# An eight-core four-layer transformer kernel on Trainium2: the order of the opening on four engines

## The chip, the cores and the metric

The kernel runs on the 8 cores of one Trainium2 chip, as one program that every core executes on its own share of the batch. No core waits for another. The metric is the device time of the slowest core in microseconds (us). An execution is timed as a whole; the profile of one execution also gives the span of each core, from its first to its last instruction.

## The reference, cut to what matters

The input x has 4 sequences of 512 tokens with 512 features. Four layers follow each other, each added to x: attention with position slopes, a feed-forward layer with quantised weights, a second attention, the feed-forward layer again. The change lies in the first attention, ahead of its scores:

```
h   = layernorm(x)                                  # no gain, no bias
qkv = clip(h @ Wqkv.T, -8, 8);  q, k, v = split(qkv)
q   = layernorm(q) * q_ln_w + q_ln_b                # over all 512 features
k   = layernorm(k) * k_ln_w + k_ln_b
s   = q_h @ k_h.T / 4 + slope_h * (key_pos - query_pos)   # 32 heads of 16, causal
out = softmax(s) @ v_h  ->  @ Wout.T
```

## The kernel before, in words

Two cores share a sequence. One (`SHORT`, the even cores) works on the first three tiles of 128 tokens, the other (`LONG`, the odd cores) on all four, since its last tile looks back at every key. Five engines run programs written out by hand; the order of the code of an engine is the order in which it works, and semaphores (`wait_ge`, `then_inc`) hold it back where it needs another engine.

Numbers are split into a rounded part and a rest, so that TensorE multiplies three times: x high by weights high, x high by weights rest, x rest by weights high. One projection of one tile is a unit (12 products of 128x512). The units come in the order `PROJECTIONS`: keys of every tile, queries of every tile, values of every tile. The text calls them K0 to K3, Q0 to Q3, V0 to V3 on a LONG core. The opening, ahead of the loop over heads, goes like this:

- SP issues the loads: three tiles of x, the key weights in four pieces, the fourth tile, the query and the value weights (1 MB each), five broadcasts over 128 partitions (the gains and biases of the two norms, 256 KB each, and the slopes), then small tables of the feed-forward layer once x has been transposed.
- ScalarE rounds the weights (`weight_first`), reads the units out of PSUM into `late` (`evacuate`), and writes the rounded normalised q and k (`high`).
- VectorE subtracts the rests of the key and query weights (`weights_rest`), clips a pair of units and takes its mean and variance (`clip_and_stats`), and normalises a pair (`normalise_qk`): a first half for each unit (subtract the mean, multiply by the gain) that needs the broadcasts, and a second half (multiply by the root, add the bias) that needs the root `u_rstd`.
- GpSimd makes masks and constants, then the columns with positions and slopes that ride along in q and k (they need all five broadcasts), the roots of the variances (a power of -1/2, one for each pair), the rests of the value weights (`weight_rest`), and the rests of q and k (`low`) but for those of the last two units, which VectorE takes.
- TensorE projects unit after unit through five PSUM banks, sends 52 filler transpositions of the identity (`keep_warm`) in four groups between waits, and then starts the loop over pairs of heads with `turn_k(0)`.

In the trace, `late_a` holds the projected units, `qkv_lo` the rests of the weights and later the transposed heads, `qkv_lo_or_heads` the weights as loaded, `stats_a` the statistics and roots, `gains_and_biases_a` and `slopes_a` the broadcasts, `wide` the keys and `qp_a` the queries with their extra columns. L1157 to L1166 are the clip and statistics, L1176 and L1183 the two halves of the norm, L1266 the rests on VectorE, L1363 those on GpSimd, L1418 to L1429 the position columns, L1442 the root, L640 a low, L1012 the reading out of a unit, L1021 a high, L1091 the rounding of weights, L771 the projection products, L778 the transpositions of k and q for the scores, L245 the fillers.

## Time and profile before

| what | us |
|---|---|
| median of 3 runs | 394.23 (393.52 to 395.01) |
| the profiled execution | 394.8 |
| its span, core 7 (four tiles) | 391.9 |
| spans of the other cores | 382.6 to 389.5 |
| busy on core 7: TensorE products, VectorE, ScalarE, GpSimd | 357.1, 222.6, 210.2, 78.7 |

The busy times are sums over a program whose stages have different limits; which engine sets the time in the opening is read from the stretch itself. The loop over heads begins on core 7 at 59.87 us, when TensorE transposes the first keys.

### The profile page before, as it was taken

Reading aid. Unit: us, or ns where it says so; the run is one execution under the profiler, and the core shown is the slowest. Engines: PE = TensorE matmul, PEld = TensorE weight load, DVE = VectorE, ACT = ScalarE, POOL = GpSimd, SP = SyncE. Lnnn points to the kernel's source line nnn.
Section 4 is the critical chain, followed back from the end, with each engine's and each line's share of the span. In section 5 each row is a group of like instructions: output and inputs, shape, how many; then the busy total and the mean of one; then the engine's idle time right before and its main releaser. Section 6 shows DMA issues by size and latency. Waiting matters only on the chain.

```text
span 391.9 us, 7087 instructions; the slowest of 8 cores (382.6 to 391.9 us)
## 1 busy us (share of the span) xinstructions
PE 357.1 (91%) x2632; PEld 241.5 (62%) x2632; DVE 222.6 (57%) x620; ACT 210.2 (54%) x428; POOL 78.7 (20%) x97
## 2 busy tenths in 40 slices
PE   5899967999999998999999999998899999998894
PEld 5667755655565554445556565586688766665782
DVE  3576796989868774007454163548133554533684
ACT  5463336777877876415554343425142766652762
POOL 4339572000000200002433330014590000000000
PEclk9999999999999997899999999999999999999999
DMA  6982003000000049800399620000302000074431
GB/s 182 285 161 12 0 2 108 0 3 2 2 2 0 22 122 238 145 2 0 91 343 315 161 65 2 1 0 2 107 31 77 2 2 3 4 207 65 137 101 35
DMA packets 30328, 29.73 MB, mean 76 GB/s; under 512 B 9744, under 2 KB 20496, under 8 KB 30032
## 3 DMA queue, kind: packets, MB, share of 16 engines
q1 hardware_dynamic: 30288, 29.21, 28.7%
q8 instruction: 24, 0.39, 0.4%
q14 instruction: 16, 0.13, 0.1%
HBM read 28.08 MB, written 1.11 MB: 75 GB/s over the span
## 4 chain that ended last, share of the span: by engine, by line
PE 45%; issue 19%; DVE 11%; ACT 7%; DMA 6%; POOL 5%; SPq 3%; PEldq 1%; PEld 1%; POOLq 0%; DVEq 0%
PE banks L1638 10%; PE banks L1667 6%; PE banks L778 5%; PE banks L863 5%; DMA slopes_a<-in_alibi_slopes 4%; PE banks L826 4%; PE banks L892 3%; DVE banks L1202 3%; PE banks L842 2%; DVE late_a L1183 2%; PE banks L1632 2%; PE banks L810 2%; PE banks L1655 2%; ACT qkv_or_probs L1042 2%; PE banks L1643 2%
## 5 line engine op out<-in xcount | busy, mean ns | idle before, releaser
L1042 ACT ACTIVATE qkv_or_probs<-banks 128x512 f32<-128x512 f32 x128 | 62.5, 543 | 16.1 <-PE banks L826 15.1
L1202 DVE CUSTOM_DVE_ANT_0 banks<-banks,tri_a 128x512 f32<-128x512 f32 (+3 forms) x128 | 59.4, 519 | 17.9 <-PE banks L842 17.5
L245 PE MATMUL banks<-ident 128*128 128x128 f32 x257 | 36.2, 286 | 8.1 <-POOL ident L1376 4.6
L771 PE MATMUL banks<-qkv_hi,x_wide_parts 128*128 128x512 f32 x152 | 39.3, 394 | 3.9 <-ACT x_wide_parts L339 1.5
L1638 PE MATMUL banks<-x_parts,gate_up_codes 128*128 128x512 f16 (+1 forms) x176 | 41.8, 380 | 0.0
L245 PEld LDWEIGHTS banks<-ident 128*128 128x128 f32 x257 | 29.9, 146 | 11.2 <-POOL ident L1376 4.6
L771 PEld LDWEIGHTS banks<-qkv_hi,x_wide_parts 128*128 128x128 f32 x152 | 28.1, 188 | 11.0 <-issue 3.6
L826 PE MATMUL banks<-qkv_lo 64*128 64x128 f32 (+3 forms) x256 | 33.3, 338 | 0.0
L1026 ACT ACTIVATE qkv_lo<-banks 128x512 fp32r<-128x512 f32 x32 | 19.2, 600 | 22.6 <-PE banks L778 22.6
L297 POOL TENSOR_TENSOR norm_stats<-norm_stats,minus_half 128x1 f32<-128x1 f32 x13 | 7.2, 555 | 119.3 <-DVE norm_stats L292 119.3
L1202 DVE CUSTOM_DVE_ANT_0 banks<-banks,tri_b 128x512 f32<-128x512 f32 x32 | 21.6, 716 | 15.1 <-PE banks L842 15.1
L1638 PEld LDWEIGHTS banks<-x_parts,gate_up_codes 128*128 128x128 f16 (+1 forms) x176 | 16.1, 100 | 20.9 <-issue 5.0
L842 PE MATMUL banks<-qkv_lo 64*128 64x512 f32 (+3 forms) x160 | 27.5, 375 | 0.8 <-DVE qp_a L1202 0.7
L1869 DVE SCALAR_TENSOR_TENSOR hid_first<-banks,scale_gu,hid_first 128x512 f32<-128x512 f32 (+1 forms) x11 | 8.3, 750 | 29.0 <-PE banks L1643 29.0
L778 PE MATMUL banks<-ident,qp_a 128*128 128x128 f32 x128 | 21.5, 293 | 3.4 <-DVE qp_a L1202 1.8
L1558 POOL TENSOR_SCALAR dn_first<-wide 128x512 fp32r<-128x512 int32 (+1 forms) x11 | 17.5, 1590 | 29.7 <-DMA wide<-in_down_q_t 26.3
L771 PE MATMUL banks<-qkv_lo,x_wide_parts 128*128 128x512 f32 x76 | 21.8, 399 | 1.2 <-POOL qkv_lo L1363 0.9
L778 PE MATMUL banks<-ident,wide 128*128 128x128 f32 x128 | 21.3, 290 | 1.7 <-ACT qkv_lo L1035 1.3
L826 PEld LDWEIGHTS banks<-qkv_lo 64*128 64x128 f32 x256 | 19.4, 188 | 5.3 <-issue 0.2
L863 PE MATMUL banks<-qkv_or_probs,late_a 128*32 128x512 f32 (+3 forms) x256 | 22.3, 469 | 0.0
L778 PEld LDWEIGHTS banks<-ident,qp_a 128*128 128x128 f32 x128 | 14.8, 148 | 10.4 <-issue 7.1
L778 PEld LDWEIGHTS banks<-ident,wide 128*128 128x128 f32 x128 | 13.8, 143 | 8.3 <-issue 3.7
(218 smaller groups left out, 690.1 us busy)
## 6 DMA issues: line engine op xcount, KB each, us to landing
wide<-in_down_q_t SPq DMA_DIRECT2D x20, 256.0 KB, 4.4
wide<-gate_up_b_parts SPq DMA_DIRECT2D x8, 352.0 KB, 7.4
wide<-in_gate_q_t SPq DMA_DIRECT2D x10, 256.0 KB, 5.3
wide<-in_up_q_t SPq DMA_DIRECT2D x10, 256.0 KB, 5.7
qkv_lo_or_heads<-in_Wqkv_t SPq DMA_DIRECT2D x2, 1024.0 KB, 10.2
x<-in_x SPq DMA_DIRECT2D x4, 256.0 KB, 4.0
qkv_lo_or_heads<-in_Wqkv_t SPq DMA_DIRECT2D x4, 256.0 KB, 4.0
late_a<-in_Wout_t SPq DMA_DIRECT2D x1, 1024.0 KB, 5.2
```

Source lines behind the costliest of these rows:

```text
L245: pe.transpose(dst[:, 0:P], ident[:], ident[:])
L771: t = pe.matmul(dst, wide_parts[:, part, k, i * P:(i + 1) * P], ws[:, o, k, :], start=(part == 0 and ws is qkv_hi and k == 0), stop=(part ...
L778: t = pe.transpose(dst[:, i * P:(i + 1) * P], src[:, i, 2 * p:2 * p + 2, :].rearrange("p h d -> p (h d)"), ident[:])
L826: t = pe.matmul(room(("T", head_unit(turned, part, h)))[:, o:o + w], k_t[hs, turned % K_RING, j * P:(j + 1) * P], q2[hs, turned % 2, QW - ...
L842: t = pe.matmul(room(("S", head_unit(p, part, h)))[:, o:o + w], q1[hs, p % 2, i * P:(i + 1) * P], k_t[hs, p % K_RING, 0:w], start=(at == 0 ...
L863: t = pe.matmul(PV_BANK[h * HW:(h + 1) * HW, QW - w:QW], v_aug[:, j, 4 * n + h, :], probs[:, ring, h % 2, scores.column[j]:scores.column[j ...
L1026: act.activation(k_t[:, p % K_RING, 0:KEYS * P], turn_room("k", p)[:, 0:KEYS * P], ACT.Copy, scale=HD ** -0.5).then_inc(k_ready, 1)
L1042: act.activation(probs[:, p % PROB_RING, h, o:o + w], room(("T", head_unit(p, part, h)))[:, 0:w], ACT.Exp).then_inc(p_ready, 1)
L1202: t = dve.tensor_tensor_reduce(out=src[:, o:o + w], in0=src[:, o:o + w], in1=tri[:, S - w:], scale=-1.0, scalar=BIG, op0=ALU.add, op1=ALU. ...
L1558: engine.tensor_scalar(dn[0:w, c, :], w_ring[0:w, c % RING, 2, :], -Q_ZERO, None, ALU.add)\
L1638: pe.matmul(dst[0:w, 0:W], gu[:, c, g, k, 0:w], xs[:, k, 0:W], start=(k == 0 and xs is x_hi), stop=False)
L1667: t = pe.matmul(bank[i][:], hs[0:w, s, i * P:(i + 1) * P], dn[0:w, c, :], start=(c == 0 and hs is h_hi), stop=False)
```

## The change

Four engines get another order in the opening, and one piece of work moves from GpSimd to VectorE.

- SP: the query and the value weights are loaded in four pieces each, and the five broadcasts are issued ahead of the value weights.
- ScalarE: reads out the first four units, rounds the value weights as they arrive, writes the highs of the first pair, reads out all other key and query units, then writes the other highs.
- VectorE: the query weights' rests come ahead of the first clip; the first pair is normalised right behind its statistics; then the second clip, the value weights' rests, the other clips, and the other norms in a row.
- GpSimd: the root of the first pair comes ahead of the position columns, that of the second behind them, the last two roots behind the first two lows. The value rests are gone from it.

```diff
@@ SP
+                    def load_weights(o):
+                        g = KINDS[o]
+                        for k in range(NK):
+                            sp.dma_start(qkv_raw[:, o, k, :], rows(a["Wqkv_t"])[:, k, g * D:(g + 1) * D])\
+                                .then_inc(qkv_in[o][k], 16)
+
                     if not is_b:
-                        for k in range(NK):
-                            sp.dma_start(qkv_raw[:, 0, k, :], rows(a["Wqkv_t"])[:, k, D:2 * D]).then_inc(qkv_in[0][k], 16)
+                        load_weights(0)
                         for i in range(SHORT.rows, share.rows):
                             load_x(sp, i)
-                        for o in (1, 2):
-                            g = KINDS[o]
-                            sp.dma_start(qkv_raw[:, o], rows(a["Wqkv_t"])[:, :, g * D:(g + 1) * D]).then_inc(qkv_in[o][0], 16)
+                        load_weights(1)
                     for dst, src in broadcasts:
                         sp.dma_start(dst, bcast(src)).then_inc(rows_in, 16)
+                    if not is_b:
+                        load_weights(2)
@@ ScalarE
                         for k in range(NK):
                             weight_first(1, k)
-                        for m in range(QK // 2 + 1):
-                            if m < QK // 2:
-                                evacuate(2 * m)
-                                evacuate(2 * m + 1)
-                            if m == 0:
-                                for k in range(NK):
-                                    weight_first(2, k)
-                            if m >= 1:
-                                high(2 * m - 2)
-                                high(2 * m - 1)
+                        for u in range(4):
+                            evacuate(u)
+                        for k in range(NK):
+                            weight_first(2, k)
+                        for u in range(2):
+                            high(u)
+                        for u in range(4, QK):
+                            evacuate(u)
+                        for u in range(2, QK):
+                            high(u)
                         for u in range(QK, UNITS - 2):
                             evacuate(u)
@@ VectorE
-                        for m in range(QK // 2 + 1):
-                            if m < QK // 2:
-                                clip_and_stats(m)
-                            if m == 0:
-                                weights_rest(1)
-                            if m >= 1:
-                                normalise_qk(m - 1)
+                        weights_rest(1)
+                        clip_and_stats(0)
+                        normalise_qk(0)
+                        clip_and_stats(1)
+                        weights_rest(2)
+                        for m in range(2, QK // 2):
+                            clip_and_stats(m)
+                        for m in range(1, QK // 2):
+                            normalise_qk(m)
                         for u in (QK - 2, QK - 1):
                             low(dve, u, last_qk_ready)
@@ GpSimd
-                    def weight_rest(o):
-                        for k in range(NK):
-                            pool.wait_ge(qkv_h, o * NK + k + 1)
-                            pool.tensor_tensor(qkv_lo[:, o, k, :], qkv_raw[:, o, k, :], qkv_hi[:, o, k, :].bitcast(F32),
-                                               ALU.subtract).then_inc(qkv_l[o], 1)
+                    def position_columns():
...
+                        pool.wait_ge(rows_in, 16 * len(broadcasts))
...
+                    def invert_pair(m):
+                        pool.wait_ge(u_eps, m + 1)
+                        pool.tensor_tensor(u_rstd[:, 2 * m:2 * m + 2], u_var[:, 2 * m:2 * m + 2], minus_half[:, 0:2],
+                                           ALU.pow).then_inc(u_inv, 1)
...
+                        invert_pair(0)
+                        position_columns()
+                        invert_pair(1)
+                    pool.wait_ge(columns_set, 4 if is_b else 11)
                     pool.sem_inc(setup_done, 1)
 
                     if not is_b:
-                        for m in range(QK // 2 + 1):
-                            if m >= 2:
-                                low(pool, 2 * m - 4)
-                            if m < QK // 2:
-                                pool.wait_ge(u_eps, m + 1)
-                                pool.tensor_tensor(u_rstd[:, 2 * m:2 * m + 2], u_var[:, 2 * m:2 * m + 2], minus_half[:, 0:2],
-                                                   ALU.pow).then_inc(u_inv, 1)
-                            if m >= 2:
-                                low(pool, 2 * m - 3)
-                            if m == 1:
-                                weight_rest(2)
+                        for u in range(2):
+                            low(pool, u)
+                        for m in range(2, QK // 2):
+                            invert_pair(m)
+                        for u in range(2, QK - 2):
+                            low(pool, u)
```

The body of `position_columns` is that of before, word for word. The order of two engines of a LONG core, at the places where the work moves:

VectorE before, from the end of the first pair's statistics to the end of its norm (`qkv_lo<-qkv_lo_or_heads,qkv_hi` is a rest of the weights, `gains_and_biases_a` marks the halves of a norm):

```order
L1166 TENSOR_SCALAR stats_a<-stats_a 128x2 [waits projection_bn_aggr]
L1266 TENSOR_TENSOR qkv_lo<-qkv_lo_or_heads,qkv_hi 128x512 [waits qkv_hi] x4
L1157 TENSOR_SCALAR late_a<-late_a 128x512 [waits projection_read] x2
L1161 BN_STATS stats_a<-late_a 128x6 [waits projection_clipped] x2
L1164 BN_AGGR stats_a<-stats_a 128x2 [waits projection_bn_stats] x2
L1166 TENSOR_SCALAR stats_a<-stats_a 128x2 [waits projection_bn_aggr]
L1176 SCALAR_TENSOR_TENSOR late_a<-late_a,stats_a,gains_and_biases_a 128x512 [waits broadcasts_loaded]
L1176 SCALAR_TENSOR_TENSOR late_a<-late_a,stats_a,gains_and_biases_a 128x512
L1183 SCALAR_TENSOR_TENSOR late_a<-late_a,stats_a,gains_and_biases_a 128x512 [waits qk_centred,projection_rstd]
L1183 SCALAR_TENSOR_TENSOR late_a<-late_a,stats_a,gains_and_biases_a 128x512 [waits qk_centred]
```

VectorE in the changed kernel, from the same place to the value weights' rests:

```order
L1169 TENSOR_SCALAR stats_a<-stats_a 128x2 [waits projection_bn_aggr]
L1179 SCALAR_TENSOR_TENSOR late_a<-late_a,stats_a,gains_and_biases_a 128x512 [waits broadcasts_loaded]
L1179 SCALAR_TENSOR_TENSOR late_a<-late_a,stats_a,gains_and_biases_a 128x512
L1186 SCALAR_TENSOR_TENSOR late_a<-late_a,stats_a,gains_and_biases_a 128x512 [waits qk_centred,projection_rstd]
L1186 SCALAR_TENSOR_TENSOR late_a<-late_a,stats_a,gains_and_biases_a 128x512 [waits qk_centred]
L1160 TENSOR_SCALAR late_a<-late_a 128x512 [waits projection_read] x2
L1164 BN_STATS stats_a<-late_a 128x6 [waits projection_clipped] x2
L1167 BN_AGGR stats_a<-stats_a 128x2 [waits projection_bn_stats] x2
L1169 TENSOR_SCALAR stats_a<-stats_a 128x2 [waits projection_bn_aggr]
L1269 TENSOR_TENSOR qkv_lo<-qkv_lo_or_heads,qkv_hi 128x512 [waits qkv_hi] x4
```

The query rests have moved ahead of the piece shown, the second pair's clip behind the first norm, and the value rests are new at the end of the piece.

GpSimd before, from the position numbers to the first lows:

```order
L1412 IOTA stats_a 128x4
L1418 COPY wide<-stats_a 128x128
L1419 COPY wide<-stats_a 128x128
L1420 CAST qp_a<-slopes_a 128x128
L1422 TENSOR_TENSOR slope_times_pos_a<-slopes_a,stats_a 128x128
L1425 CAST qp_a<-slope_times_pos_a 128x128
L1426 TENSOR_TENSOR qp_a<-slopes_a,qp_a 128x128
L1429 TENSOR_TENSOR qp_a<-slope_times_pos_a,qp_a 128x128
L1442 TENSOR_TENSOR stats_a<-stats_a,minus_half 128x2 x2
L1363 TENSOR_TENSOR qkv_lo<-qkv_lo_or_heads,qkv_hi 128x512 x4
L640 TENSOR_TENSOR wide<-late_a,wide 128x32x16
```

GpSimd in the changed kernel (L1391 is the root, L639 a low):

```order
L1391 TENSOR_TENSOR stats_a<-stats_a,minus_half 128x2
L1367 IOTA stats_a 128x4
L1369 IOTA stats_a 128x4
L1375 COPY wide<-stats_a 128x128
L1376 COPY wide<-stats_a 128x128
L1377 CAST qp_a<-slopes_a 128x128
L1379 TENSOR_TENSOR slope_times_pos_a<-slopes_a,stats_a 128x128
L1382 CAST qp_a<-slope_times_pos_a 128x128
L1383 TENSOR_TENSOR qp_a<-slopes_a,qp_a 128x128
L1386 TENSOR_TENSOR qp_a<-slope_times_pos_a,qp_a 128x128
L1391 TENSOR_TENSOR stats_a<-stats_a,minus_half 128x2
L639 TENSOR_TENSOR wide<-late_a,wide 128x32x16 x2
```

One root stands ahead of the columns now, and the four subtractions of value weights between the roots and the lows are gone.

## Rows read from the trace of the kernel before

**Rows 1.** Cores: span and mean granted TensorE clock.

```profile
core 0: 387.3 us, clock 0.981
core 1: 389.5 us, clock 0.990
core 7: 391.9 us, clock 0.986
```

**Rows 2.** The page, core 7: GB/s in 40 equal slices of 9.8 us.

```profile
GB/s 182 285 161 12 0 2 108 0 3 2 2 2 0 22 122 238 145 2 0 91 343 315 161 65 2 1 0 2 107 31 77 2 2 3 4 207 65 137 101 35
```

**Rows 3.** Chain of waits, core 7, opening: start us, us, what.

```profile
5.83 0.43 SPq L681
...
11.24 17.34 DMA slopes_a<-in_alibi_slopes
...
44.28 2.00 ACT wide L1021 x2
46.28 0.97 ACT late_a L1012 x2
...
59.87 0.65 PE banks L778 x4
```

**Rows 4.** Loads of the first 60 us, core 7: KB each, median us to landing.

```profile
qkv_lo_or_heads<-in_Wqkv_t SPq DMA_DIRECT2D x2, 1024.0 KB, 10.2
```

**Rows 5.** VectorE in order of time, core 7: start us, busy us, instructions.

```profile
24.55 2.49 DVE L1266 TENSOR_TENSOR qkv_lo<-qkv_lo_or_heads,qkv_hi 128x512 fp32r<-128x512 f32 x4
26.95 0.75 DVE L1157 TENSOR_SCALAR late_a<-late_a 128x512 f32<-128x512 f32 x2
...
29.23 1.66 DVE L1176 SCALAR_TENSOR_TENSOR late_a<-late_a,stats_a,gains_and_biases_a 128x512 f32<-128x512 f32 x2
...
37.11 2.50 DVE L1157 TENSOR_SCALAR late_a<-late_a 128x512 f32<-128x512 f32 x2 [1.60 <-ACT late_a L1012]
...
41.13 1.41 DVE L1176 SCALAR_TENSOR_TENSOR late_a<-late_a,stats_a,gains_and_biases_a 128x512 f32<-128x512 f32 x2
...
50.55 2.43 DVE L1183 SCALAR_TENSOR_TENSOR late_a<-late_a,stats_a,gains_and_biases_a 128x512 f32<-128x512 f32 x2
...
55.25 2.42 DVE L1183 SCALAR_TENSOR_TENSOR late_a<-late_a,stats_a,gains_and_biases_a 128x512 f32<-128x512 f32 x2
```

**Rows 6.** GpSimd in order of time, core 7.

```profile
28.72 0.41 POOL L1418 COPY wide<-stats_a 128x128 f32<-128x128 f32 x1 [6.15 <-DMA slopes_a<-in_alibi_slopes]
...
32.32 1.37 POOL L1442 TENSOR_TENSOR stats_a<-stats_a,minus_half 128x2 f32<-128x2 f32 x2 [0.21 <-POOL qp_a L1429]
33.64 5.68 POOL L1363 TENSOR_TENSOR qkv_lo<-qkv_lo_or_heads,qkv_hi 128x512 fp32r<-128x512 f32 x4
...
50.48 1.29 POOL L640 TENSOR_TENSOR wide<-late_a,wide 128x512 f32<-128x512 f32 x1
```

**Rows 7.** TensorE in order of time, core 7.

```profile
25.29 2.30 PE L771 MATMUL banks<-qkv_lo,x_wide_parts 128*128 128x512 f32 x4
...
39.38 0.50 PE L771 MATMUL banks<-qkv_lo,x_wide_parts 128*128 128x512 f32 x1 [0.91 <-POOL qkv_lo L1363]
...
41.55 1.07 PE L771 MATMUL banks<-qkv_lo,x_wide_parts 128*128 128x512 f32 x4
...
46.90 1.17 PE L771 MATMUL banks<-qkv_hi,x_wide_parts 128*128 128x512 f32 x4 [0.65 <-ACT late_a L1012]
...
49.74 2.34 PE L245 MATMUL banks<-ident 128*128 128x128 f32 x20
```

**Rows 8.** TensorE in order of time, core 0.

```profile
36.25 0.50 PE L771 MATMUL banks<-qkv_lo,x_wide_parts 128*128 128x512 f32 x1 [1.58 <-POOL qkv_lo L1363]
...
41.16 3.62 PE L771 MATMUL banks<-qkv_hi,x_wide_parts 128*128 128x512 f32 x8
...
49.50 5.84 PE L245 MATMUL banks<-ident 128*128 128x128 f32 x52
```

**Rows 9.** Core 0, a stretch: engines' busy us (instructions), granted clock, DMA.

```profile
41.00:46.00 5.00, 5.00 (x14) 3.90 (x14) 4.97 (x9) 0.55 (x1) 3.31 (x3) 0.57 0.00 0
```

More of the change, by code:

```diff
@@ L465, in attention @@
                 x_in = [sem(f"x_loaded_{i}") for i in range(NT)]
-                qkv_in = [[sem(f"key_weights_loaded_{k}") for k in range(NK)], [sem("query_weights_loaded")],
-                          [sem("value_weights_loaded")]]
+                qkv_in = [[sem(f"{kind}_weights_loaded_{k}") for k in range(NK)] for kind in ("key", "query", "value")]
                 a_in = sem("low_a_loaded")
@@ L1359, in gpsimd @@
                 def gpsimd(pool):
-                    def weight_rest(o):
-                        for k in range(NK):
-                            pool.wait_ge(qkv_h, o * NK + k + 1)
-                            pool.tensor_tensor(qkv_lo[:, o, k, :], qkv_raw[:, o, k, :], qkv_hi[:, o, k, :].bitcast(F32),
-                                               ALU.subtract).then_inc(qkv_l[o], 1)
+                    def position_columns():
+                        pool.iota(pos, pattern=[[P * UNSCALE, NT]], base=0, channel_multiplier=UNSCALE,
+                                  allow_small_or_imprecise_dtypes=True).then_inc(pos_step, 1)
+                        pool.iota(neg_pos, pattern=[[-P, NT]], base=0, channel_multiplier=-1,
+                                  allow_small_or_imprecise_dtypes=True).then_inc(pos_step, 1)
+                        pool.wait_ge(pos_step, 2)
+                        pool.wait_ge(columns_set, 4)
+                        pool.wait_ge(rows_in, 16 * len(broadcasts))
+                        shape = [P, NT, H]
+                        pool.tensor_copy(kp[:, :, :, AUX], pos.unsqueeze(2).to_broadcast(shape)).then_inc(columns_set, 1)
+                        pool.tensor_copy(kp[:, :, :, AUX + 1], pos.unsqueeze(2).to_broadcast(shape)).then_inc(columns_set, 1)
+                        pool.tensor_copy(qp[:, :, :, AUX].bitcast(F32R), slopes.unsqueeze(1).to_broadcast(shape))\
+                            .then_inc(columns_set, 1)
+                        pool.tensor_tensor(slope_pos, slopes.unsqueeze(1).to_broadcast(shape),
+                                           neg_pos.unsqueeze(2).to_broadcast(shape), ALU.mult).then_inc(columns_set, 1)
+                        pool.wait_ge(columns_set, 8)
+                        pool.tensor_copy(qp[:, :, :, AUX + 2].bitcast(F32R), slope_pos).then_inc(columns_set, 1)
+                        pool.tensor_tensor(qp[:, :, :, AUX + 1], slopes.unsqueeze(1).to_broadcast(shape),
+                                           qp[:, :, :, AUX], ALU.subtract).then_inc(columns_set, 1)
+                        pool.wait_ge(columns_set, 9)
+                        pool.tensor_tensor(qp[:, :, :, AUX + 3], slope_pos, qp[:, :, :, AUX + 2], ALU.subtract)\
+                            .then_inc(columns_set, 1)
@@ L1432, in gpsimd @@
-                    pool.wait_ge(columns_set, last)
-                    pool.wait_ge(tri_step, 7)
+                        invert_pair(0)
+                        position_columns()
+                        invert_pair(1)
+                    pool.wait_ge(columns_set, 4 if is_b else 11)
                     pool.sem_inc(setup_done, 1)
                     if not is_b:
-                        for m in range(QK // 2 + 1):
-                            if m >= 2:
-                                low(pool, 2 * m - 4)
-                            if m < QK // 2:
-                                pool.wait_ge(u_eps, m + 1)
-                                pool.tensor_tensor(u_rstd[:, 2 * m:2 * m + 2], u_var[:, 2 * m:2 * m + 2], minus_half[:, 0:2],
-                                                   ALU.pow).then_inc(u_inv, 1)
-                            if m >= 2:
-                                low(pool, 2 * m - 3)
-                            if m == 1:
-                                weight_rest(2)
+                        for u in range(2):
[4 more added lines that the diff above has]
+                            low(pool, u)
```

26 lines of the change are left out of this document (1 added, 25 removed).

## The prediction

> **What bounds the kernel now.** I read the spans of the cores first. The time is that of the slowest core: core 7 with 391.9 us, then core 1 with 389.5; core 0, one of those that hold three tiles, needs 387.3 [rows 1]. The profiled execution took 394.8 us, so 2.9 lie outside the span, and it stands 0.6 above the median of 394.23.
>
> The whole change lies ahead of the first transposition for the scores (`turn_k(0)`), so the second view is the chain of waits up to there, on core 7. It is no chain of TensorE: the broadcast of the slopes is issued at 11.24 and lands 17.34 later, GpSimd's position columns wait for it, a root waits behind them, VectorE for the root, ScalarE for VectorE; `turn_k(0)` comes at 59.87 [rows 3]. The third view is the order in time on each engine. The reader is to see three things there. VectorE finishes the first statistics at 24.55, yet the second half of the first normalisation can't start before the root, which GpSimd reaches at 32.32, because it held the position columns from 28.72 [rows 5, 6]. Then GpSimd subtracts the value weights' rests for 5.68 us, from 33.64 [rows 6]. And TensorE, whose last value unit ends at 49.74, sends 52 filler transpositions and waits until 59.87 [rows 3, 7].
>
> **The change, part by part.** (K, Q, V are units of keys, queries, values; a clip is `clip_and_stats`, a norm is `normalise_qk`, a low is the subtraction of `low`.)
>
> 1. *Broadcasts ahead of the value weights.* Ahead of the slopes' last byte 1 MB less is queued. At 285 GB/s, the rate of the stretch in which this traffic runs [rows 2], that is 3.7 us: the broadcasts are complete at 28.57 - 3.7 = 24.9. The value weights' last byte now comes where the slopes' came, 28.57, since the bytes ahead of it are the same; today the two 1 MB loads land in the middle 10.2 after their issue [rows 4], far ahead of their use. Four loads in place of one, twice, are six more issues on SP of 0.43 each [rows 3], while the queue is full of earlier bytes: nothing. Without that cover they would be 2.6.
>
> 2. *The first root ahead of the positions.* It needs only the statistics, complete at 24.6; two roots take 1.37, so one is done at 25.3 [rows 5, 6]. VectorE's wait for it, until 33.0 (32.32 and half of 1.37), goes. What is late next: the broadcasts at 24.9, by 0.3 behind the statistics. The columns now run beside VectorE's first norm; the first half that ran beside them took 1.66 in place of 1.41, so I add 0.25 [rows 5].
>
> 3. *Query rests ahead of the first clip.* Now TensorE's four low products of Q0 wait for them: they take 2.30 in place of 1.07 [rows 7]. This gives TensorE 1.2; VectorE had nothing else to do there.
>
> 4. *Value rests on VectorE.* Added there: four subtractions, 2.40 (24.55 to 26.95 for the query ones). Removed from GpSimd: 5.68. They also stood in VectorE's way: the two clips at 37.11 took 2.50, those at 26.95 took 0.75 [rows 5, 6]. TensorE's wait of 0.91 for them goes too [rows 7]. Queued behind the rests on VectorE are clip 2 and all that follows; the rests wait for ScalarE's casts of the value weights. Two copies of that size take 0.97 [rows 3], so the last cast ends at about 28.57 + 0.5 = 29.1; VectorE comes to the rests at 24.9 + 2.8 + 0.25 + 2.3 = 30.2 (durations below), so they don't wait.
>
> 5. *Norms follow the statistics.* No work goes; ScalarE can read out all query units without standing behind a norm, and TensorE's last unit no longer waits 0.65 for its bank [rows 7].
>
> **The sum on core 7.** After this VectorE never waits long, so I add up its work from 24.9: four norms of two halves of 1.41 are 11.3; three clips of 2.28 (26.95 to 29.23) are 6.8; rests 2.4; columns 0.25 [rows 5]. That is 20.7 and ends at 45.6. The unknown is what GpSimd's six lows cost VectorE, as all now run beside it. A pair of norm instructions took 2.43 when one low of 1.29 ran beside it, 1.41 free [rows 5, 6]: 1.02 each, 6.1 for six. VectorE ends at 51.8. From its last norm (55.25 + 2.42 = 57.67) to `turn_k(0)` it takes 2.2 today: 54.0 in place of 59.87, a gain of 5.9. Bounds of the unknown: nothing, if the lows fall into work that does not mind them, and 1.75, as the clip pair lost beside the weights (2.50 against 0.75): 6.1 becomes 0 to 10.5. I take the value of the norms, which are most of what runs there.
>
> TensorE could go earlier: 49.74 less 1.2, 0.91 and 0.65 is 47.0, and 52 fillers take 5.84 [rows 7, 8]: 52.8. So VectorE ends last, by 1.2.
>
> *A rule against it.* The rows show 1.02 per low. The Trainium skill, "SBUF — State Buffer", section "SBUF: two separate sides", says that GpSimd and VectorE hold a shared pair of ports by turns, for a whole instruction, when VectorE reads two tensors. By that the price of a low is up to its whole length, and the subtractions moved to VectorE are themselves such instructions; the clip row, where two instructions lost 1.75, agrees. What it would make of the time is the second rival.
>
> *Other cores.* Core 1 is 2.4 us shorter than core 7 and has the same program, so it stays below unless it gains under 3.5. On the three-tile cores TensorE is the bound: on core 0 the value rests stop it four times, for 1.58 the first time, and then eight products take 3.62 [rows 8], the mean granted clock over that stretch being 0.57, so most of it ran at 1.2 GHz and not at 2.4 [rows 9]. With rests ready earlier core 0 gains more than the 1.3 that it needs to stay below the new core 7. So the span becomes 391.9 - 5.9 = 386.0, the profiled time 388.9, and against the median 394.23 - 5.9 = 388.3.
>
> **The rivals.**
>
> A. *Fillers set the end.* If the lows cost next to nothing, `turn_k(0)` stands at TensorE's 52.8: gain 7.1, 387.1. For it: statistics and rests alternate with norms. Against it: four of six lows come while the last three norms run.
>
> B. *VectorE stands for the whole of each low.* 1.29 in place of 1.02, six times, is 1.6 later: gain 4.3, 389.9. With the 1.75 of the clip row it is 4.4 later, gain 1.5, 392.7, the far end. For it: the clip row, and that value rests now run beside the first two lows. Against it: the norm pairs that met a low, 2.43 and 2.42 [rows 5].
>
> C. *The value weights come late.* ScalarE's casts of them now stand ahead of the first two `high` copies (2.00 for two, [rows 3]) and of reading out Q0 and Q1 (0.97). From landing at t: 0.5 + 2.0 + 1.0 + two clips 4.6 + three norms 8.5 + four lows 4.1 + 2.2 = t + 22.9. At 28.57 this is 51.5, hidden. From t = 31.1 it decides; at 33 the gain is 4.0, 390.2; at 35, 2.0.
>
> D. *Slower by the same mechanism.* It decides from t = 37.0. With t = 40 it costs 3.0: 397.2. For it: the tables' loads are issued in the same stretch and could mix in. Against it: 8 us more than the slopes need now, with the same bytes.
>
> E. *Given back.* The attention loop could wait for something that does not move. Against it: the chain right behind `turn_k(0)` is one of compute, and the only loads that the loop's first steps use are the tables, which are issued early in the opening. 394.2.
>
> **How the numbers follow.** The forecast 0.58, A 0.12, B 0.12, C 0.08, D 0.04, E 0.06. The likeliest case gives 388.3; one low more or less on either side makes it 387 to 389.5. A, with 1 us more should core 0 and core 7 both gain as much as TensorE allows, carries the range down to 386.0; B's stretch up to its far end and C carry it to 391.6; D, E and the ends of B and C are left out. About 0.5%, 2 us, is what a measurement of this kernel can tell from no change. Faster by more than that: forecast, A, B but for its far end (0.10), and C with t below 35 (0.06): 0.86. Within 0.5%: E, the rest of C and that end, 0.10. Slower: D, 0.04.
>
> **What would show it.** On core 7 `turn_k(0)` near 54 (52.8 if A, 57 if B). The first root ahead of the columns, before 26. VectorE without an idle time above 1 us between 25 and 51, and the value rests there near 30. Slopes landed near 25, the value weights near 28.6. No low product of TensorE waiting for GpSimd. Norm pairs at 2.4 where a low runs beside them. On core 0 no stretch below full clock around 41 to 46. The prediction is wrong if the slopes land no earlier, if ScalarE waits for value weights past 31, or if the stretch after `turn_k(0)` becomes longer by what the opening lost.

## The result, and the profile after

| | median us | executions |
|---|---|---|
| before | 394.62 | 393.52 to 397.04 (4) |
| changed | 390.55 | 388.82 to 393.13 (4) |

The ratio is 0.9886, with a 95% interval of 0.9839 to 0.9933: faster by 1.1%, 4.1 us. The forecast was 388.3 in 386.0 to 391.6, so the side and the range hold, and the point is 2.2 too low: 1.8 because the gain is 4.1 in place of 5.9, and 0.4 because the fourth execution moved the median of before from 394.23 to 394.62. Here and below a median takes in every execution, while a ratio leaves out the slow ones (one die at a lower granted clock, or more than 1.5% above the fastest), of which e2, e6, e8, e9 and e11 had one each and e5 two.

The cores of the profiled execution of the changed kernel (span and mean granted clock), answering [rows 1]; it took 393.13 us, the longest of the four:

```profile
core 0: 380.0 us, clock 0.998
core 1: 382.8 us, clock 0.997
core 5: 385.4 us, clock 0.992
core 7: 389.9 us, clock 0.977
```

Core 1 has become 6.7 shorter and core 0 7.3, but core 7 only 2.0. VectorE of the changed kernel, core 7, in order of time (answers [rows 5]; L1160 to L1169 are the clip and statistics, L1179 and L1186 the halves of a norm, L1269 the weights' rests, L639 a low):

```profile
20.43 3.00 DVE L1269 TENSOR_TENSOR qkv_lo<-qkv_lo_or_heads,qkv_hi 128x512 fp32r<-128x512 f32 x4
23.35 0.95 DVE L1160 TENSOR_SCALAR late_a<-late_a 128x512 f32<-128x512 f32 x2
24.23 1.27 DVE L1164 BATCH_NORM_STATS2 stats_a<-late_a 128x6 f32<-128x512 f32 x2
...
25.75 0.17 DVE L1169 TENSOR_SCALAR stats_a<-stats_a 128x2 f32<-128x2 f32 x1
25.82 1.41 DVE L1179 SCALAR_TENSOR_TENSOR late_a<-late_a,stats_a,gains_and_biases_a 128x512 f32<-128x512 f32 x2
27.17 1.45 DVE L1186 SCALAR_TENSOR_TENSOR late_a<-late_a,stats_a,gains_and_biases_a 128x512 f32<-128x512 f32 x2
...
31.35 3.59 DVE L1269 TENSOR_TENSOR qkv_lo<-qkv_lo_or_heads,qkv_hi 128x512 fp32r<-128x512 f32 x4
34.86 1.85 DVE L1160 TENSOR_SCALAR late_a<-late_a 128x512 f32<-128x512 f32 x2
36.63 1.27 DVE L1164 BATCH_NORM_STATS2 stats_a<-late_a 128x6 f32<-128x512 f32 x2
...
43.16 2.46 DVE L1179 SCALAR_TENSOR_TENSOR late_a<-late_a,stats_a,gains_and_biases_a 128x512 f32<-128x512 f32 x2
...
50.26 2.42 DVE L1186 SCALAR_TENSOR_TENSOR late_a<-late_a,stats_a,gains_and_biases_a 128x512 f32<-128x512 f32 x2
53.13 0.69 DVE L639 TENSOR_TENSOR qp_a<-late_a,qp_a 128x512 f32<-128x512 f32 x1 [0.45 <-ACT qp_a L1025]
```

No instruction of VectorE between 20.43 and the low at 53.13 has a wait in brackets: it works through. GpSimd of the same core (answers [rows 6]; L1391 is a root, L1375 the first position column):

```profile
26.07 1.07 POOL L1391 TENSOR_TENSOR stats_a<-stats_a,minus_half 128x2 f32<-128x2 f32 x1 [2.38 <-DVE stats_a L1169]
...
27.40 0.81 POOL L1375 COPY wide<-stats_a 128x128 f32<-128x128 f32 x1
...
32.55 3.54 POOL L639 TENSOR_TENSOR wide<-late_a,wide 128x512 f32<-128x512 f32 x2
...
43.75 3.03 POOL L639 TENSOR_TENSOR wide<-late_a,wide 128x512 f32<-128x512 f32 x2 [1.95 <-ACT wide L1025]
48.49 2.98 POOL L639 TENSOR_TENSOR qp_a<-late_a,qp_a 128x512 f32<-128x512 f32 x2 [1.71 <-ACT qp_a L1025]
```

The root now waits for statistics, and the columns no longer for the slopes. ScalarE, where the value weights arrive, and TensorE at the end of the opening (answers [rows 7]; L245 the fillers, L782 the first transposition):

```profile
28.73 0.62 ACT L1094 CAST qkv_hi<-qkv_lo_or_heads 128x512 fp32r<-128x512 f32 x1 [1.71 <-DMA qkv_lo_or_heads<-in_Wqkv_t]
```

```profile
46.27 2.35 PE L245 MATMUL banks<-ident 128*128 128x128 f32 x20
49.84 1.53 PE L245 MATMUL banks<-ident 128*128 128x128 f32 x12 [1.23 <-POOL qp_a L639]
51.53 1.75 PE L245 MATMUL banks<-ident 128*128 128x128 f32 x14 [0.15 <-POOL qp_a L639]
53.88 0.87 PE L245 MATMUL banks<-ident 128*128 128x128 f32 x6 [0.60 <-DVE qp_a L639]
54.88 0.63 PE L782 MATMUL banks<-ident,wide 128*128 128x128 f32 x4
```

TensorE's part ends at 46.27 in place of 49.74, and it then waits for lows: `turn_k(0)` comes at 54.88 in place of 59.87. On core 0 the stretch of [rows 9] shows full clock:

```profile
41.00:46.00 5.00, 5.00 (x47) 4.78 (x46) 4.31 (x4) 2.29 (x4) 4.33 (x4) 1.00 0.00 0
```

**Where core 7 lost what it had gained.** 5.0 us won at `turn_k(0)` are 2.0 at the end of its span. The second attention's first products wait for VectorE's addition of the bias. Core 7 of before there, core 7 of the changed kernel (TensorE, then two stretches), and core 5 of the same execution:

```profile
284.03 1.15 PE L771 MATMUL banks<-qkv_hi,x_wide_parts 128*128 128x512 f32 x4 [1.31 <-DVE late_b L1195]
```

```profile
279.88 1.75 PE L775 MATMUL banks<-qkv_hi,x_wide_parts 128*128 128x512 f32 x4 [2.15 <-DVE late_b L1198]
```

```profile
270.00:280.00 10.00, 7.39 (x32) 5.51 (x31) 1.09 (x3) 1.23 (x3) 5.77 (x11) 1.00 0.46 105
280.00:290.00 10.00, 10.00 (x38) 8.07 (x39) 2.96 (x6) 4.71 (x5) 8.70 (x8) 0.83 0.08 20
```

```profile
277.11 1.17 PE L775 MATMUL banks<-qkv_hi,x_wide_parts 128*128 128x512 f32 x4 [1.75 <-DVE late_b L1198]
```

Core 7 waited 2.15, and the next ten microseconds have a mean granted clock of 0.83: it is 0.50, the level of 1.2 GHz, from 281 to 283 us, and full again from 284. Core 5 waited 1.75, and its products run at full clock. Before reached the same products on core 7 at 284.03, that is 224.16 after its `turn_k(0)`; now it is 225.00. So 0.84 went in that stretch, as much as the bias wait grew (1.31 to 2.15). The other 2.2 went behind it (before 107.9 from there to the end of the span, now 110.0), and the slow products make 1.7 of them: they take 1.75, 1.91 and 2.24 for four, four and eight, in before 1.15, 1.07 and 1.98.

This is not peculiar to the changed kernel: before, run again (e5), has it on core 7 too, with 2.05 for the four products. But the changed kernel has it on core 7 in its second profile as well (e1: 1.61 for the four, behind a wait of 1.82). That is one four-tile core in two profiles of before and one in each of the two of the changed kernel; whether the change made it more frequent, these runs do not show.

### The profile page after: what moved, and what is told of

It is laid out like the page before. It is cut to its first block, busy times and chain, and to the rows that moved or that the text cites. A ratio compares the mean times of both kernels' runs of the same rounds, so it can differ in the third digit from the quotient of the medians.

```text
span 389.9 us, 7093 instructions; the slowest of 8 cores (379.9 to 389.9 us)
## 1 busy us (share of the span) xinstructions
PE 357.7 (92%) x2632; PEld 243.8 (63%) x2632; DVE 224.9 (58%) x624; ACT 210.7 (54%) x428; POOL 76.2 (20%) x93
## 4 chain that ended last, share of the span: by engine, by line
PE 48%; issue 20%; DVE 14%; ACT 7%; POOL 3%; DMA 3%; SPq 2%; PEldq 1%; PEld 1%; POOLq 0%; DVEq 0%
PE banks L1639 10%; PE banks L1668 6%; PE banks L782 5%; PE banks L867 5%; PE banks L830 4%; PE banks L896 3%; DVE banks L1205 3%; PE banks L775 3%; PE banks L846 2%; PE banks L1633 2%; PE banks L814 2%; PE banks L1656 2%; DVE late_a L1186 2%; ACT qkv_or_probs L1046 2%; DVE qkv_lo L1269 2%
## 5 line engine op out<-in xcount | busy, mean ns | idle before, releaser
L245 PE MATMUL banks<-ident 128*128 128x128 f32 x257 | 36.2, 286 | 6.6 <-POOL ident L1404 4.6
L245 PEld LDWEIGHTS banks<-ident 128*128 128x128 f32 x257 | 30.0, 146 | 9.7 <-POOL ident L1404 4.6
L775 PEld LDWEIGHTS banks<-qkv_hi,x_wide_parts 128*128 128x128 f32 x152 | 28.7, 192 | 10.4 <-issue 3.4
L782 PE MATMUL banks<-ident,qp_a 128*128 128x128 f32 x128 | 21.5, 293 | 3.4 <-DVE qp_a L1205 1.8
L782 PE MATMUL banks<-ident,wide 128*128 128x128 f32 x128 | 21.3, 290 | 1.7 <-ACT qkv_lo L1039 1.3
L782 PEld LDWEIGHTS banks<-ident,qp_a 128*128 128x128 f32 x128 | 14.8, 147 | 10.4 <-issue 7.1
L782 PEld LDWEIGHTS banks<-ident,wide 128*128 128x128 f32 x128 | 13.8, 143 | 8.3 <-issue 3.7
```

The lines of the kernel that those rows point to most:

```text
L245: pe.transpose(dst[:, 0:P], ident[:], ident[:])
L775: t = pe.matmul(dst, wide_parts[:, part, k, i * P:(i + 1) * P], ws[:, o, k, :], start=(part == 0 and ws is qkv_hi and k == 0), stop=(part ...
L782: t = pe.transpose(dst[:, i * P:(i + 1) * P], src[:, i, 2 * p:2 * p + 2, :].rearrange("p h d -> p (h d)"), ident[:])
```

## The experiments

Each run has one start of `turn_k(0)` for each core, from its profile; the column gives the mean over the four-tile cores 1, 3, 5, 7, and core 7. The times and ratios stand against before on the same chip: e1 to e4 ran on one chip (before 394.80), e5 to e8 (before 395.83) and e9 to e11 (393.86) on another.

| run | mean | core 7 | median us | ratio to before (interval) |
|---|---|---|---|---|
| before, first profile | 58.77 | 59.87 | | |
| e5 before again | 60.28 | 57.93 | 395.86 | 1.001 (0.9959 to 1.0061) |
| e6 first root only | 59.15 | 60.43 | 395.06 | 1.0024 (0.9988 to 1.006) |
| e2 old load order | 56.41 | 56.92 | 393.66 | 0.9953 (0.9916 to 0.9991) |
| e7 query rests behind the clip | 56.09 | 55.71 | 392.22 | 0.9933 (0.9897 to 0.9969) |
| e3 value rests on GpSimd | 55.92 | 56.56 | 390.82 | 0.9900 (0.9862 to 0.9938) |
| changed, first profile | 54.87 | 54.88 | 390.55 | 0.9886 (0.9839 to 0.9933) |
| e1 changed again | 54.84 | 55.20 | 390.71 | 0.9899 (0.9863 to 0.9934) |
| e9 changed, fewer fillers | 54.80 | 54.84 | 391.50 | 0.9925 (0.9889 to 0.9961) |
| e4 lows on VectorE | 53.86 | 54.99 | 388.97 | 0.9875 (0.9826 to 0.9924) |
| e10 the same again | 52.54 | 52.49 | 388.61 | 0.989 (0.9847 to 0.9933) |
| e11 e8 again | 51.78 | 51.28 | 384.67 | 0.9792 (0.9742 to 0.9843) |
| e8 lows on VectorE, fewer fillers | 51.04 | 50.38 | 386.18 | 0.9764 (0.9704 to 0.9824) |

The mean start is the more telling number: the slowest core is a different one from execution to execution, but all four cores start the loop within 0.4 to 3.7 us of each other. It is still the number of one execution. The two profiles of before differ by 1.5, those of e4 and e10 by 1.3, those of e8 and e11 by 0.7, those of the changed kernel by 0.03. So a difference of less than 1.5 needs a row that shows its cause.

The spans give a second measure, since every execution lists them. Averaged over the four-tile cores and the executions behind the ratios they are 390.1 for before and 386.0 for e1 on the one chip; on the other, 389.7 for before and 386.5, 383.6 and 381.4 for e9, e10 and e11.

**e1.** The changed kernel unedited, as the mark for the others.

> The changed kernel once more, beside the next three. Both theories: 1 to 1.5% under the kernel before, and the first transposition of keys (turn_k(0)) near 55 us on the four-tile cores.

390.71, 0.9899 (0.9863 to 0.9934). The gain repeats, at 4.1 us.

**e2.** The value weights' loads ahead of the broadcasts again, all else as changed:

```diff
                         load_weights(1)
+                        load_weights(2)
                     for dst, src in broadcasts:
                         sp.dma_start(dst, bcast(src)).then_inc(rows_in, 16)
-                    if not is_b:
-                        load_weights(2)
```

> The changed kernel with the value weights loaded ahead of the broadcasts again. Theory (VectorE works without a gap from the query rests to the last norm, and its run sets the end of the opening): the broadcasts land 2 to 4 us later, near 28.5, VectorE idles ahead of the first norm from about 26 on, and turn_k(0) comes 2.5 later on the four-tile cores that get them last, near 57.5; time 1.5 to 2.5 above the changed kernel. Rival (the order of loads is hidden behind other waits): turn_k(0) near 55, time as the changed kernel.

VectorE on core 7 now waits ahead of its first norm:

```profile
25.73 0.17 DVE L1168 TENSOR_SCALAR stats_a<-stats_a 128x2 f32<-128x2 f32 x1
27.97 1.44 DVE L1178 SCALAR_TENSOR_TENSOR late_a<-late_a,stats_a,gains_and_biases_a 128x512 f32<-128x512 f32 x2 [2.06 <-DMA slopes_a<-in_alibi_slopes]
```

It waits 2.06, and `turn_k(0)` is 1.7 later there than in e1 (2.0 and 2.5 on cores 3 and 5). On core 1 it is the same to 0.01 (54.76 and 54.75). The time is 393.66, 3.0 above e1, where 1.5 to 2.5 were expected. VectorE on core 1, same run:

```profile
25.82 1.42 DVE L1178 SCALAR_TENSOR_TENSOR late_a<-late_a,stats_a,gains_and_biases_a 128x512 f32<-128x512 f32 x2 [0.21 <-DMA slopes_a<-in_alibi_slopes]
```

So the load order is worth what the slopes are late on a core, and that differs: core 1 of before had them at 24.83, core 7 at 28.72. GpSimd of before, core 1, which answers the first row of [rows 6]:

```profile
24.83 0.76 POOL L1418 COPY wide<-stats_a 128x128 f32<-128x128 f32 x1 [2.76 <-DMA slopes_a<-in_alibi_slopes]
```

**e3.** The value rests back on GpSimd, behind the second root, all else as changed:

```diff
 VectorE
                         clip_and_stats(1)
-                        weights_rest(2)
 GpSimd
                         invert_pair(1)
...
+                        weight_rest(2)
```

> The changed kernel with the value weights' rests back on GpSimd, ahead of its first two lows. Theory: on the four-tile cores VectorE loses 3.6 us of work, but its clips and first norms collide with four subtractions of GpSimd and the lows come 5.7 later, so turn_k(0) stays at 54 to 56; on the three-tile cores TensorE waits for the rests again and turn_k(0) comes 3 to 5 later than in the changed kernel; time 0 to 2 above the changed kernel. Rival (only VectorE's own instructions count, not the collisions): turn_k(0) 2.4 to 3.6 earlier, near 52, time 2 to 3 below.

VectorE, core 7, has no rests to do, and stands still for a late unit; its clips run beside the rests and take 1.85 as in the changed kernel:

```profile
34.66 1.85 DVE L1160 TENSOR_SCALAR late_a<-late_a 128x512 f32<-128x512 f32 x2 [3.18 <-ACT late_a L1016]
```

The mean start is 1.1 later than in e1 (2.4 and 1.4 on cores 1 and 7, under 0.4 on cores 3 and 5) and the time the same (390.82 against 390.71). On core 0 TensorE waits for rests, and its clock falls as in [rows 8, 9]: the eight products below have a mean granted clock of 0.54, so most of them ran at 1.2 GHz. TensorE, e3, core 0:

```profile
38.37 0.50 PE L775 MATMUL banks<-qkv_lo,x_wide_parts 128*128 128x512 f32 x1 [0.72 <-POOL qkv_lo L1367]
38.70 3.40 PE L775 MATMUL banks<-qkv_hi,x_wide_parts 128*128 128x512 f32 x8
```

Core 0 starts its loop at 52.35, against 47.93 in e1; the other three-tile cores start 1.0 to 2.1 later than in e1, less than the 3 to 5 expected, and core 2 no later than in the changed kernel's first profile (48.91 against 49.94). So the moved rests are worth 4 us of opening on core 0 and less on the other three-tile cores. Those were the slowest in only two of e1's ten executions, and in the time nothing is seen of it.

**e4 and e10.** All low parts on VectorE, two behind the last statistics, two behind each of the later norms:

```diff
 VectorE
+                        for u in range(2):
+                            low(dve, u)
                         for m in range(1, QK // 2):
                             normalise_qk(m)
+                            for u in (2 * m - 2, 2 * m - 1) if m >= 2 else ():
+                                low(dve, u)
 GpSimd
-                        for u in range(2):
-                            low(pool, u)
...
-                        for u in range(2, QK - 2):
-                            low(pool, u)
```

> The changed kernel with all lows on VectorE, none on GpSimd. Theory (a low on GpSimd stops VectorE for about 1 us, and one on VectorE takes 0.65): six lows cost VectorE 3.9 in place of 6.4, so turn_k(0) comes 2 to 2.5 earlier, near 52.5 on the four-tile cores, where TensorE's fillers take over; time 1.5 to 2.5 below the changed kernel. Rival (GpSimd's lows run beside VectorE at no cost): VectorE's run gets 3.9 longer, turn_k(0) near 58.8, time 3 to 4 above.

VectorE, e4, core 7: every norm takes 1.41 (2.42 to 2.46 in the changed kernel), and four lows take 2.48, so 0.62 each:

```profile
48.06 1.41 DVE L1179 SCALAR_TENSOR_TENSOR late_a<-late_a,stats_a,gains_and_biases_a 128x512 f32<-128x512 f32 x2
49.38 1.41 DVE L1186 SCALAR_TENSOR_TENSOR late_a<-late_a,stats_a,gains_and_biases_a 128x512 f32<-128x512 f32 x2
50.71 2.48 DVE L639 TENSOR_TENSOR qp_a<-late_a,qp_a 128x512 f32<-128x512 f32 x4
```

That is the price of a low on GpSimd made visible: about 1.02 of VectorE's time when GpSimd does it, 0.62 when VectorE does. But `turn_k(0)` came only at 54.99, since TensorE was late: its value products ended at 48.62 (46.27 in the changed kernel's first profile), and 52 fillers followed. Core 7 shows a granted clock of 0.81 around 24 to 36 us in all four profiles of this chip. e4, core 7, that stretch, and a row of it:

```profile
24.00:36.00 12.00, 12.00 (x48) 9.95 (x47) 11.93 (x28) 6.37 (x10) 6.26 (x11) 0.81 0.59 109
```

```profile
27.06 2.27 PE L775 MATMUL banks<-qkv_hi,x_wide_parts 128*128 128x512 f32 x8
```

Eight products take 2.27 there and 1.98 at full clock. So e4 left two things mixed, and e5, e8, e10 were made to part them.

> The earlier run with all low parts on VectorE and 32 fillers, again, since its profile had a granted clock of 0.81 from 24 to 36 us. Theory (without the low clock the fillers still set the end): value products end near 46 instead of 48.6 on core 7, VectorE's lows near 50 to 51, the last filler and turn_k(0) near 52.5, 1.5 to 2 us behind the run with 10 fillers, and the time 1 to 2 us above that run's, ratio to before about 0.981. Rival (the fillers cost nothing): ratio 0.977, turn_k(0) near 50.5 to 51.

At full clock in that stretch (1.00 on core 7), TensorE of e10, core 7:

```profile
45.80 2.35 PE L245 MATMUL banks<-ident 128*128 128x128 f32 x20
48.94 3.71 PE L245 MATMUL banks<-ident 128*128 128x128 f32 x32 [0.79 <-DVE qp_a L639]
52.49 0.60 PE L782 MATMUL banks<-ident,wide 128*128 128x128 f32 x4
```

The value products end at 45.80. Behind one wait of 0.79 for a low, the 32 fillers run without a stop until `turn_k(0)` at 52.49, though VectorE's last low ends near 50.7 (48.21 and 2.48). In the changed kernel the fillers waited for lows; here the lows wait for nobody and the fillers set the end. The opening is as expected. The time, 0.989 against an expected 0.981, is not: the mean start is 2.3 earlier than in e1, and yet the interval of the ratio holds that of e1. In the spans of the four-tile cores the earlier start does show: 6.1 under before, in e1 4.1.

**e5.** Before, unedited, for its profile.

> The kernel before, unchanged, for its trace on this chip. In the profiles of the four runs so far every core has a granted clock of about 0.81 from 24 to 38 us, and eight products take 2.27 us there; in the first profiles of before and of the changed kernel they take 1.98. Theory: this belongs to the execution or the chip and not to the change, so before shows about 0.81 in the same stretch too, and the time ratio is 1.000 within 0.4%. Rival: it is what the change does where the products have no more holes; then before shows 1.00 in that stretch.

It shows 1.00 in that stretch on core 7, and so do the profiles of the edited kernels e6 to e11, all of this second chip. The same kernel has 0.81 in e4 and 1.00 in e10, so the low clock is not the change's. The expectation that before would show it too is neither borne out nor refuted, as this run fell on the other chip; what sets the 0.81 stays open.

**e6.** Before, with only the first root moved ahead of the position columns:

```diff
+                        pool.wait_ge(u_eps, 1)
+                        pool.tensor_tensor(u_rstd[:, 0:2], u_var[:, 0:2], minus_half[:, 0:2], ALU.pow).then_inc(u_inv, 1)
...
-                            if m < QK // 2:
+                            if 1 <= m < QK // 2:
```

> Kernel before, with the first root ahead of the positions on GpSimd and nothing else. Theory (the parts work only together): on core 7 the second norm of the first pair no longer waits for the root and starts near 30.9 instead of 33.05 us, but VectorE still finds its next key unevacuated (it waited for ScalarE at 37.11 and 46.79), so turn_k(0) moves by under 1 us and the time by 0 to 1 us, ratio 0.9975 to 1.000. Rival (the root is a good part of the gain): turn_k(0) 2 us earlier and 2 us of time, ratio 0.995.

VectorE, core 7 (this execution is 1.2 later at this place than before's first profile, 25.78 against the 24.55 of [rows 5]):

```profile
25.78 2.49 DVE L1266 TENSOR_TENSOR qkv_lo<-qkv_lo_or_heads,qkv_hi 128x512 fp32r<-128x512 f32 x4
...
32.59 3.48 DVE L1183 SCALAR_TENSOR_TENSOR late_a<-late_a,stats_a,gains_and_biases_a 128x512 f32<-128x512 f32 x2
37.66 2.52 DVE L1157 TENSOR_SCALAR late_a<-late_a 128x512 f32<-128x512 f32 x2 [1.60 <-ACT late_a L1012]
```

The wait for the root is gone, but the norm now runs beside GpSimd's value rests and takes 3.48, and the next clip waits 1.60 for ScalarE, as it did before. The mean start, 59.15, lies between the two of before (58.77 and 60.28), and the interval of the ratio leaves room for a gain of 0.5 us at most. The most visible stall of the opening, removed alone, was worth nothing that these runs can tell.

**e7.** The changed kernel, with the query rests behind the first clip, as before had them:

```diff
-                        weights_rest(1)
                         clip_and_stats(0)
+                        weights_rest(1)
                         normalise_qk(0)
```

> Changed kernel, with the first query's rests behind the first clip and its statistics instead of ahead of them. Theory (VectorE's order only shifts a sum): statistics done near 24.5 instead of 25.9, but VectorE then stands still 1.6 to 1.9 us ahead of the clip, as before did, and the first norm starts near 27.0 instead of 25.8; turn_k(0) about 1.2 us later on cores 1, 3, 5, 7, TensorE waits 1 to 2 us for the query's rests near 25, time 0.5 to 1.5 us above the changed kernel's, ratio to before about 0.993. Rival (the late statistics are what cost): the first norm starts 1.3 us earlier and all behind it too, ratio about 0.986.

VectorE, core 7 (this execution runs 1.06 ahead of the changed kernel's first profile there):

```profile
21.34 0.92 DVE L1160 TENSOR_SCALAR late_a<-late_a 128x512 f32<-128x512 f32 x2 [1.87 <-ACT late_a L1016]
...
23.78 2.58 DVE L1269 TENSOR_TENSOR qkv_lo<-qkv_lo_or_heads,qkv_hi 128x512 fp32r<-128x512 f32 x4
26.28 1.47 DVE L1179 SCALAR_TENSOR_TENSOR late_a<-late_a,stats_a,gains_and_biases_a 128x512 f32<-128x512 f32 x2
```

The statistics end earlier, the first norm starts later (27.34 with the shift taken off, in place of 25.82), and the mean start moves by 1.2 to 56.09, as the theory had it. The 0.9933 is the expected value; its interval overlaps the changed kernel's, so the opening decides here and not the time. The query rests stand well where the change put them, and the late statistics were its price.

**e8 and e11.** The low parts on VectorE, and 10 fillers in place of 32 behind the first 20:

```diff
-                        for done, value, n in ((qk_ready, QK - 3, 12), (qk_ready, QK - 2, 14), (last_qk_ready, 1, 6)):
+                        for done, value, n in ((qk_ready, QK - 3, 4), (qk_ready, QK - 2, 4), (last_qk_ready, 1, 2)):
```

> Changed kernel, with all low parts on VectorE (as the earlier run) and 10 filler transposes behind the value products' first 20 instead of 32. Theory (with the lows on VectorE the fillers have become what is waited for on the long cores): turn_k(0) near 53.5 on core 7, where the last low ends, instead of 55.0, time 0.5 to 1.5 us below the earlier run's, ratio to before about 0.984. Rival (the fillers keep TensorE's clock up, or the gain is lost behind turn_k(0)): granted clock under 1.00 behind the value products, ratio 0.988 or more.

> The fastest so far again, all low parts on VectorE and 10 fillers, on the chip of these runs, to stand beside the two others: ratio 0.974 to 0.981, turn_k(0) 50 to 51.5 on cores 1, 3, 5, 7 at full clock.

TensorE, e11, core 7:

```profile
46.30 2.35 PE L245 MATMUL banks<-ident 128*128 128x128 f32 x20
49.43 1.65 PE L245 MATMUL banks<-ident 128*128 128x128 f32 x10 [0.78 <-DVE qp_a L639]
51.28 0.63 PE L782 MATMUL banks<-ident,wide 128*128 128x128 f32 x4 [0.21 <-issue]
```

`turn_k(0)` comes at 51.28 (50.38 in e8, where 53.5 was expected from e4, which had the low clock). From 44 to 56 us the granted clock stays 1.00 with fewer fillers on all four-tile cores of both profiles but core 3 of e11, which has 0.86. Ratios 0.9764 (0.9704 to 0.9824) and 0.9792 (0.9742 to 0.9843): by the ratios 4 to 5 us beyond the change, and the fastest version here.

**e9.** The same cut of the fillers in the changed kernel, lows on GpSimd.

> Changed kernel, low parts on GpSimd as it has them, and 10 filler transposes behind the value products' first 20 instead of 32. Theory (VectorE and the low parts set the end of the opening, the fillers only fill): turn_k(0) stays where the last low ends, 54.5 to 55.0 on cores 1, 3, 5, 7, and the ratio to before stays that of the changed kernel, 0.987 to 0.993. Rival (the fillers set the end, as the prediction's first rival had it): turn_k(0) 1 to 2 us earlier, ratio 0.985 or less.

TensorE, e9, core 7:

```profile
51.50 0.66 PE L245 MATMUL banks<-ident 128*128 128x128 f32 x4 [1.01 <-POOL qp_a L639]
53.85 0.62 PE L245 MATMUL banks<-ident 128*128 128x128 f32 x2 [1.70 <-DVE qp_a L639]
54.84 1.09 PE L782 MATMUL banks<-ident,wide 128*128 128x128 f32 x4 [0.37 <-issue]
```

The waits grow by what the fillers shrank (0.60 became 1.70), and `turn_k(0)` stays at 54.84. But its four transpositions take 1.09, and in the changed kernel 0.63: from 52 to 60 us the granted clock is 0.50 to 0.83 on the four-tile cores, where both profiles of the changed kernel have 1.00 on all of them. The third group of key transpositions begins 5.0 to 5.9 behind `turn_k(0)`, in the changed kernel 4.1 on each core. So fillers that did not set the end of the opening still held TensorE's clock, and without them the start of the loop loses 0.8 to 1.8 us.

Neither edit does it alone: fewer fillers 0.9925, lows on VectorE 0.989, both 0.979, all on one chip. Part of what the shorter filler groups gain lies outside the spans. In each of the 24 executions of e8, e9 and e11, 1.75 to 1.93 us of the time lie outside the longest span; in the other runs it is 2.4 to 3.1 on average. Why, no run shows. The step from e10 to e11 is 3.9 us of medians: 0.8 is the opening (52.54 to 51.78), 1.2 lies outside the spans (3.08 and 1.84 on average), and the rest is not explained.

## Why the prediction was right or wrong, point by point

- **Load order, confirmed, and its size varies by core.** The slopes landed at 23.6 on core 7 (issued at 11.9, 11.7 to landing; predicted 24.9), and the value weights' last piece at 28.7 (predicted 28.57); the old order costs 2 us on core 7 and nothing on core 1 (e2).
- **Root ahead of the columns, right in place only.** The root began at 26.07, where 24.6 was put, as it waits for the statistics; e6 shows that its wait was covered by the next one, ScalarE's late unit.
- **Query rests, the step that was mis-sized.** The statistics were put at 24.6, complete as before, with the remark that VectorE "had nothing else to do there". Its rests took 3.00 in place of 2.40 beside GpSimd's masks, filled the idle time and more, and pushed clip and statistics: complete at 25.92. VectorE's sum began at 25.82 and not at 24.9: 0.9 us.
- **The sum itself, right.** From 25.82 to 52.68 are 26.9 us; 20.7 + 6.1 = 26.8 were predicted. Four lows beside the last norms cost (2.46 + 2.44 + 2.42 + 2.42) - 4 x 1.41 = 4.1, as 1.02 each makes; the two others met the value rests and a clip, 3.59 - 2.49 and 1.85 - 0.75, together 2.2. The tail was 2.2 (52.68 to 54.88), as predicted.
- **The rule weighed against it.** The Trainium skill, "SBUF — State Buffer", section "SBUF: two separate sides", has the pair of ports held for a whole instruction when VectorE reads two tensors. The trace agrees in part: norms and subtractions lose 1.0 to 1.1 for each low beside them while the statistics lose nothing beside GpSimd's subtractions (in e3 those run from 32.22 to 37.65, and two statistics that start at 36.43 take 1.27, as at 36.63 in the changed kernel). But a low takes 1.29 with VectorE idle too (before, core 7, at 45.41), and by that whole length the sum would have been rival B; the measured price is 1.02. The prediction counts the clip row for the rule, but as it tells the rule the clip is no case of it: a clip reads one tensor (`late_a<-late_a`). It loses 1.1 beside a low all the same.
- **From core 7 to the median, the other miss.** "The span becomes 391.9 - 5.9" took the gain of one core of one execution for that of whichever core is last. Core 7 was 1.1 later in that profile than the mean of the four-tile cores (59.87 against 58.77), since its slopes were, and it gained 5.0. Over the executions behind the ratios the spans of the four-tile cores shrank by 4.1 (390.1 to 386.0, e1), as the medians did. The two misses, 0.9 for the start of the sum and 0.9 from core 7 to all cores, make the 1.8 by which the gain fell short. The mean starts can't show this so closely: with the one profile of before or the other the gain is 3.9 or 5.4.
- **What was luck.** The likeliest case was put at 387 to 389.5, and 390.55 lies outside it, in the part of the range that B and C had added. By the time alone B (389.9) and C (390.2) come closer than the forecast. What speaks for its mechanism is the sum of VectorE, and not the time.
- **The rivals.** Fillers as the bound (A): no, by e9, but true as soon as the lows leave GpSimd (e10). B with its 1.29: no, the price was 1.02. C: no, the weights came at 28.7. D: no. E: in the loop itself no; on core 7 of one execution 3.0 of 5.0 were lost at the second attention and behind it, 2.5 of them to the longer bias wait and the low clock.
- **Not tested alone.** Part 5, the new order of ScalarE and of the later norms, has no run of its own; what it gives without the rest is not shown.

## What to carry to other kernels

When several stalls stand one behind the other on different engines, price each by what is late next: here the most visible one, removed alone, gave nothing, and the gain came with all of them together. Add up the work of the engine that will never wait, with what its neighbour's instructions cost it: in the opening, 0.62 us of its own work was cheaper than 1.02 of waiting for GpSimd to do it. Before cutting work that only fills time, look at the clock behind it: e9 moved no wait that mattered, and its loop started at a clock of 0.50 to 0.83. And where the slowest core changes from execution to execution, work out the gain as a mean over the cores that can be last, not on the one whose profile happens to be shown.

## What was not expected of the hardware

A granted clock of 0.81, neither of the two levels nor a mix of them within the stretch (eight products at 2.27 throughout, 1.98 before and after), held on core 7 from about 24 to 38 us in all four profiles of one chip and in none of the seven of the other, for one and the same kernel too. The rests of the query weights, which met GpSimd's masks and copies of bf16, took 3.00, against 2.48 to 2.58 for rests with neither these nor a low beside them; GpSimd's instructions took longer too (its copies 1.55, and 0.85 in e7, where the rests come later). And a bias wait of 2.15 was followed by ten microseconds at a mean clock of 0.83, one of 1.82 on core 7 of e1 by slow products as well, while one of 1.75 on core 5 of the first execution, one of 2.21 on core 5 of e5 and one of 2.29 on core 7 of e9 were followed by full clock; what decides is open.
